# First stage of a gated cross-attention and expert kernel: tokens turned in 32x32 blocks on VectorE and moved by GpSimd's transfers instead of turned on TensorE

**Profile.** How to read it: one execution, slowest core, us unless ns; L and a number is a source line. 1 busy time by engine, 2 the same in 40 slices (tenths; PEclk the granted TensorE clock), 3 DMA queues, 4 the chain that set the end, 5 groups by cost and what they waited for, 6 DMA issues and landing times.

```text
span 1485.9 us, 24374 instructions
## 1 busy us (share of the span) xinstructions
PE 1416.6 (95%) x8624; PEld 1253.0 (84%) x8624; DVE 1041.1 (70%) x1682; ACT 785.9 (53%) x2029; POOL 191.1 (13%) x200
## 2 busy tenths in 40 slices
PE   7999988999999999999999999999998899989885
PEld 6888887999999899999899999899997588888774
DVE  4422238777788777787877787887787587656657
ACT  4212226555566555566655566655555445767660
POOL 0000000000000000000000000000026124777740
PEclk9999999999999999999999999999999999999998
DMA  8576555344454433463443365444324206876419
GB/s 264 156 231 170 142 198 157 123 135 125 149 179 146 139 121 121 161 180 127 142 150 118 123 179 167 133 136 138 119 90 144 99 1 211 258 252 212 150 29 339
DMA packets 189622, 230.98 MB, mean 155 GB/s; under 512 B 22675, under 2 KB 123063, under 8 KB 185418
## 3 DMA queue, kind: packets, MB, share of 16 engines
q1 hardware_dynamic: 179530, 212.77, 45.3%
q0 software_dynamic: 9984, 16.82, 3.5%
HBM read 161.85 MB, written 83.36 MB: 165 GB/s over the span
## 4 chain that ended last, share of the span: by engine, by line
PE 67%; DVE 6%; ACT 5%; issue 3%; DMA 2%; another core or an unknown queue 2%; SPq 0%; ACTq 0%; POOL 0%; DVEq 0%; POOLq 0%
PE ps_q L84 8%; PE ps_y L84 8%; PE ps_y L86 7%; PE ps_y L85 7%; PE ps_q L85 7%; PE ps_q L86 7%; PE ps_s L1082 5%; PE bank L84 3%; PE bank L86 3%; PE bank L85 2%; PE ps_s L1084 2%; PE ps_o L84 2%; PE ps_o L86 2%; PE ps_o L85 2%
## 5 line engine op out<-in xcount | busy, mean ns | idle before, releaser
L84 PE MATMUL ps_q<-xt,wq_hi 128*128 128x256 f32 x1024 | 296.3, 289 | 2.3 <-PEq L119 1.7
L85 PE MATMUL ps_q<-xt,wq_lo 128*128 128x256 f32 x1024 | 289.4, 283 | 0.0
L86 PE MATMUL ps_q<-xt,wq_hi 128*128 128x256 f32 x1024 | 289.4, 283 | 0.0
L903 ACT ACTIVATE s_sb<-s_sb,nmax 128x128 f32<-128x128 f32 x512 | 200.5, 394 | 148.5 <-DVE nmax L991 148.5
L84 PE MATMUL ps_y<-wo_hi,o_hi 128*128 128x512 f32 x512 | 204.6, 400 | 7.2 <-DVE wo_lo L935 3.6
L86 PE MATMUL ps_y<-wo_lo,o_hi 128*128 128x512 f32 x512 | 203.5, 398 | 0.0
L85 PE MATMUL ps_y<-wo_hi,o_lo 128*128 128x512 f32 x512 | 202.6, 396 | 0.0
L84 PEld LDWEIGHTS ps_q<-xt,wq_hi 128*128 128x128 f32 x1024 | 195.2, 191 | 2.9 <-issue 2.1
L85 PEld LDWEIGHTS ps_q<-xt,wq_lo 128*128 128x128 f32 x1024 | 195.8, 191 | 0.0
L86 PEld LDWEIGHTS ps_q<-xt,wq_hi 128*128 128x128 f32 x1024 | 195.6, 191 | 0.0
L883 ACT ACTIVATE o_hi<-ps_o 128x512 fp32r<-128x512 f32 x128 | 76.1, 595 | 183.2 <-PE ps_o L86 183.0
(11 more groups left out here) (261 smaller groups left out, 3160.2 us busy)
## 6 DMA issues: line engine op xcount, KB each, us to landing
xt<-x_scratch SPq DMA_DIRECT2D x32, 1024.0 KB, 5.6
p_table<-p_blocks SPq DMA_DIRECT2D x128, 256.0 KB, 2.0
p_lo<-p_table SPq DMA_DIRECT2D x512, 64.0 KB, 2.1
w_raw<-in_L_ffn_ew SPq DMA_DIRECT2D x93, 256.0 KB
v_full<-v_out SPq DMA_DIRECT2D x64, 128.0 KB, 2.6
k_full<-k_out SPq DMA_DIRECT2D x16, 512.0 KB, 2.8
w_raw<-in_L_xattn_Wq SPq DMA_DIRECT2D x16, 512.0 KB, 5.9
kt_raw<-k_full SPq DMA_DIRECT2D x32, 256.0 KB, 2.8
```

What stands on the lines that cost most here:

```text
L84: pe.matmul(out, w_hi, x_hi, start=first, stop=False)
L85: pe.matmul(out, w_lo, x_hi, start=False, stop=False)
L86: return pe.matmul(out, w_hi, x_lo, start=False, stop=last)
L903: last = act.activation(s_sb[:, i], s_sb[:, i], ACT.Exp, bias=nmax[:, i:i + 1], accum_out=sums[:, i:i + 1])
```

**Old kernel.**

| | us |
|---|---|
| median of 3 runs | 1467.69 (1464.2 to 1468.52) |
| span of the profiled execution | 1485.9 |
| stage one in it (to the start of the last K copy) | 200.8 |
| TensorE busy in it, by the page | 1416.6 (95%) |
| VectorE, ScalarE, GpSimd busy | 1041.1, 785.9, 191.1 |

**Computes.**

```python
x = x + tanh(g_xattn[0]) * xattn(layernorm(x), ctx_4096, Wq, Wk, Wv, Wo)
x = x + tanh(g_ffn[0]) * ffn(layernorm(x), ...)
...
hidden_states = concatenate([context, latents], axis=1)   # x and context: (32, 64, 512)
q = (latents @ Wq)                                        # Wq: (512, 4096)
k = (hidden_states @ Wk)                                  # Wk, Wv: (512, 512)
v = (hidden_states @ Wv)
```

**Modification.** The context and x of octet 0 are turned on TensorE as before. For octets 1 to 3 TensorE turns nothing. VectorE turns each unit in 32x32 blocks (`turn`, into `blocks`), and GpSimd issues 16 transfers for each source of an octet (`move`), each of 64 KB from 32 partitions of `blocks` to 32 partitions of `turned`, in runs of 512 bytes. ScalarE and VectorE split from `turned` instead of `ps_t` (`tok_turned`, `tok_turned_low`). There is one `blocks` and one `turned`, used in turn by context and x.

The order moves too. The context of the next octet is loaded one octet earlier, in four transfers, and turned in front of the K copies (for octet 1 inside octet 0's V phase). The context's split of the next octet stands behind K copies 1 and 2, and behind it the turning of x (`turn_x`). The split of x stands in the next octet, behind its second V copy on ScalarE. The statistics of the last eight tiles of x move from octet 0 to octet 1. All octets take the units in octet 0's order: four of context, then four of x. The weights' and late x's semaphores are merged.

```diff
+        blocks = b.sb("blocks", [P, 4, C, 4, 32])
+        turned = b.sb("turned", [P, C, 4, 4, 32])
...
             for o in range(OCTETS):
                 for u in range(UNITS):
-                    if u == 7 and o + 1 < OCTETS:
-                        sp.wait_ge(transposed, UNITS * o + 7)
-                        sp.dma_start(ctx_raw[:, 0], ctx_v[o + 1][:, 0]).then_inc(ctx_in[0], 16)
-                        sp.dma_start(ctx_raw[:, 1:4], ctx_v[o + 1][:, 1:4]).then_inc(ctx_in[1], 16)
+                    if o == 0 and u == 3:
+                        sp.wait_ge(transposed, 4)
+                        load_ctx(1)
+                    if o and u == 6 and o + 2 < OCTETS:
+                        sp.wait_ge(blocks_made, blocks_by(o + 1, 0))
+                        load_ctx(o + 2)
...
+                if o == 0:
+                    sp.wait_ge(blocks_made, blocks_by(1, 0))
+                    load_ctx(2)
...
+            def move(o, src):
+                pool.wait_ge(blocks_made, blocks_by(o, src))
+                if src or o > 1:
+                    pool.wait_ge(tok_lo_made, UNITS * o + 4 * src)
+                for i in range(4):
+                    for j in range(4):
+                        pool.dma_start(turned[32 * j:32 * j + 32, :, i].rearrange("p c t s -> p c (t s)"),
+                                     blocks[32 * i:32 * i + 32, j].rearrange("p c t s -> p c (t s)")
+                                     ).then_inc(moved, 16)
+            for o in range(1, OCTETS):
+                move(o, 0)
+                move(o, 1)
...
+            def tok_turned(o, u):
+                src, i = unit(u)
                 if u == 0 and o >= 2:
                     act.wait_ge(x_stored[o % 2], 64)
+                act.wait_ge(moved, moves_by(o, src))
+                act.activation(tok_part(tok_hi[o % 2], u), turned_part(u), ACT.Copy).then_inc(tok_hi_made, 1)
...
             for o in range(OCTETS):
                 for u in range(UNITS):
-                    if u + 1 < UNITS:
-                        tok(o, u + 1)
+                    if o == 0 and u + 1 < UNITS:
+                        tok(u + 1)
...
+                    if o and u == 1:
+                        for late in range(4, UNITS):
+                            tok_turned(o, late)
+                    if o == 1 and u == 4:
+                        std_of(8, TILES)
                 if o == 0:
                     std_of(4, 8)
                 if o + 1 < OCTETS:
-                    tok(o + 1, 0)
+                    for u in range(4):
+                        tok_turned(o + 1, u)
...
+            def turn(o, u):
+                src, t = unit(u)
+                if t == 0 and (src or o > 1):
+                    dve.wait_ge(moved, moves_by(o, src) - 256)
+                if src:
+                    dve.wait_ge(normed_made, 4 * o + t + 1)
+                else:
+                    dve.wait_ge(ctx_in[1], 16 + 64 * o)
+                tile = normed[t % 2][:] if src else ctx_raw[:, t, :]
+                dve.transpose(blocks[:, :, :, t, :], tile.rearrange("p (c j r) -> p j c r", c=C, j=4)
+                              ).then_inc(blocks_made, 1)
...
+                if u == 6:
+                    turn_ctx(1)
...
+                    for u in range(4, UNITS):
+                        tok_turned_low(o, u)
+                    if o + 1 < OCTETS:
+                        turn_ctx(o + 1)
+                        if o == 1:
+                            rstd_of(8, TILES, 3)
+                        normalise(4 * o + 4)
+                        normalise(4 * o + 5)
                 for job in range(UNITS):
                     k_copy(o, job)
...
+                    if o + 1 < OCTETS and job in (1, 2):
+                        tok_turned_low(o + 1, 2 * job - 2)
+                        tok_turned_low(o + 1, 2 * job - 1)
+                    if o + 1 < OCTETS and job == 2:
+                        turn_x(o + 1)
...
-                    if u + 1 < UNITS and not (o == 0 and u == 0):
-                        transposes(o, u + 1)
+                    if o == 0 and 0 < u < UNITS - 1:
+                        transposes(u + 1)
                     v_job(o, u)
...
-                    if o + 1 < OCTETS and job == 5:
-                        transposes(o + 1, 0)
                     k_job(o, job)
```

More of the change, by code:

```diff
@@ L142, in stage_one @@
         ps_k = [b.ps(f"ps_k{i}", [P, 512]) for i in range(2)]
-        x_in = [b.sem(f"x_in{i}") for i in range(OCTETS)]
+        gates_in = b.sem("gates_in")
+        late_in = b.sem("late_x_in")
+        x_in = [b.sem(f"x_in{i}") for i in range(2)] + [late_in] * (OCTETS - 2)
         ctx_in = [b.sem(f"ctx_in{i}") for i in range(2)]
-        kv_in = [b.sem(f"kv_in{i}") for i in range(4)]
-        gates_in = b.sem("gates_in")
+        kv_in = [b.sem(f"wv_in{i}") for i in range(2)] + [b.sem("wk_in")] * 2
         consts_made = b.sem("consts_made")
@@ L167, in stage_one @@
         x_stored = [b.sem(f"x_stored{i}") for i in range(2)]
+        blocks_made = b.sem("blocks_made")
+        moved = b.sem("moved")
         x_v = a["x"].rearrange("b s d -> (b s) d").rearrange("(o i p) d -> o p i d", i=4, p=P)
@@ L173, in stage_one, with unit, blocks_by, moves_by @@
         UNITS = 8
-        def unit(o, u):
-            return (u // 4, u % 4) if o == 0 else (u % 2, u // 2)
+        ctx_rows = a["ctx_4096"].rearrange("b s d -> (b s) d").rearrange("(o i t s) d -> o t i s d", i=4, t=4, s=32)
+        def unit(u):
+            return u // 4, u % 4
+        def blocks_by(o, src):
+            return UNITS * (o - 1) + 4 * src + 4
+        def moves_by(o, src):
+            return 256 * (2 * (o - 1) + src + 1)
+        def turned_part(u):
+            src, i = unit(u)
+            return turned[:, :, :, i, :] if src else turned[:, :, i].rearrange("p c t s -> p c (t s)")
+        def tok_part(buf, u):
+            src, i = unit(u)
+            part = buf[:, src, :, i * P:(i + 1) * P]
+            return part.rearrange("p c (i s) -> p c i s", i=4) if src else part
         def half_of(w, piece):
@@ L214, in _ @@
                                      v_out[u % 4][64 * bb:64 * bb + 64]).then_inc(v_stored[u % 4], 16)
-                    if u in (5 if o == 0 else 4, 7):
+                    if u in (5, 7):
                         half = u // 7
@@ new lines, in _ @@
+            for u in range(UNITS):
+                if u + 1 < UNITS:
+                    tok_low(u + 1)
+                if u == 1:
+                    dve.wait_ge(x_in[0], 16)
+                    stats_of(0, 4)
+                if u == 2:
+                    rstd_of(0, 4, 1)
+                    normalise(0)
+                    normalise(1)
+                if u in (4, 5):
+                    normalise(u - 2)
+                if u in (5, 6):
+                    split_low(u - 3, wk_lo, wk_hi)
+                if u == 6:
+                    turn_ctx(1)
+                if u >= 4:
+                    if u == 4:
+                        dve.wait_ge(x_in[1], 16)
+                    stats_of(u, u + 1)
@@ L400, in _, with transposes @@
             pe.wait_ge(consts_made, 4)
-            def transposes(o, u):
-                src, i = unit(o, u)
-                n = UNITS * o + u
+            def transposes(u):
+                src, i = unit(u)
                 if src == 0:
-                    pe.wait_ge(ctx_in[min(i, 1)], 16 * (o + 1))
+                    pe.wait_ge(ctx_in[min(i, 1)], 16)
                 else:
-                    pe.wait_ge(normed_made, 4 * o + i + 1)
-                if n >= 2:
-                    pe.wait_ge(tok_lo_made, n - 1)
+                    pe.wait_ge(normed_made, i + 1)
+                if u >= 2:
+                    pe.wait_ge(tok_lo_made, u - 1)
                 tile = normed[i % 2] if src else ctx_raw[:, i, :]
```

92 lines of the change are left out of this document (42 added, 50 removed).

**Outcome.** The kernel now needs 0.61% more time.

The changed kernel is **slower**: 1473.37 us (median of six runs, 1471.9 to 1476.51) against 1464.38 us for the kernel before beside it (six runs, 1461.45 to 1468.52), ratio 1.0061 with a 95% interval of 1.0045 to 1.0077, or 9.0 us. The forecast was 1465.6, no difference that can be told. The profiled execution of the changed kernel took 1474.64 us, its span is 1472.9. The span of 1485.9 shown of before is that of an execution whose third stage ran long, so spans are not subtracted here; stage one is, by the time at which stage two starts.

A forecast was written before the change was run, and what follows sets the result against it. TensorE's own work was taken to bound stage one. Transposes removed and waits added, -11.8 + 4.9 + 2.8 + 2.0 = -2.1 us, gave 1467.7 - 2.1 = 1465.6, no difference that can be told; the range was 1462 to 1490.

The forecast's parts named there:

- the landing behind the move's last issue in octet 0: Octet 0, first move: its data taken to be there 2.5 us behind the last issue, so at 49.9.
- octet 1's context: Its load in octet 0 there by about 31, needed at 34.4; if late, first wait up to 4 us longer.
- Transposes, -11.8: Octets 1 to 3 lose the transposes of 24 units on TensorE, 0.49 us each: 11.8 us won.
- Transfers, 0.65 us, bounds 0.5 and 1.33: GpSimd's price for each of a move's 16 transfers: 0.65 us, 10.4 in all.
- The comparison with the gates: GpSimd's plain transfers, 0.73 and 0.58 us, taken as the price of a move's, both in 128 pieces.
- First wait, 4.9: Octet 0: K job 4, due at 47.5, waits 4.9 us for K copy 2, which ends at 52.4.
- Job 5 of octet 0, 2.8, with half the clock hidden under it: K job 5 waits 2.8 us for K copy 3; job 4's extra 2.7 at half clock costs nothing.
- 1.0 each in octets 1 and 2: K job 5 waits 1.0 us for K copy 3 in each of these octets, 2.0 in all.
- the 2.6 us of room for the moved context: Octet 1: moved context copied at 91.6, asked for by VectorE at 94.2; transfers may cost 0.81 before it waits.
- Moving as the bound: Rival, slower: from about 0.8 us a transfer the two moves of an octet outlast TensorE; 1487 to 1516; chance 0.37.
- a late landing only: Rival, no change: landing of 5.8 us, sum +2.6, 1470.3; chance 0.48 together with the forecast.
- The 1.1 us that the prediction gives for such a pair: Octet 0: two normalisations on VectorE beside the first move lock GpSimd out, adding 1.1 us to the first wait.

The follow-up runs named there:

- e6: Changed kernel, context load cut by partitions, x's turnings spread behind K copies 2 to 4, octet 2's context and octet 0's later x stores behind K copy 3; stage two 199.38.
- e8: Changed kernel with only octet 2's context load and the second half of octet 0's x stores put behind K copy 3 of octet 0; ratio 1.0072 to the kernel before.
- e1: Changed kernel with the contexts of octets 1 to 3 loaded by groups of 32 partitions, not by tiles; ratio 1.0054 to the kernel before.
- e10: Changed kernel, context cut by partitions, octet 1's loaded earlier, other loads later, x's turnings spread, moved x taken behind the third V copy; 1456.12 us, ratio 0.9943.
- e5: Changed kernel with context load cut by partitions, x's turnings spread behind K copies 2 to 4, and octet 2's context loaded behind K copy 3; stage two at 204.98.

**Why the prediction was wrong.**

**The step that failed** is the landing behind the move's last issue in octet 0. The prediction took 2.5 us, "near the first" of its bounds 1.5 and 5.8, since V's stores land in 2.6 in the median of the stage. It measured 6.7, beyond the upper bound. A median over 64 stores is not the price of the stretch from 40 to 55 us, where the change itself puts octet 2's context beside x's stores and the move; e6 and e8 show that with 2 MB less there it is 2.0 and 1.9 us.

**The second term that was mis-sized** is octet 1's context, "there by about 31", with up to 4 us more as a bound. It came at 38.3. The load was taken at the 6.4 us of the old one, cut by 128 partitions; the new cut has a quarter of the rate, and e1 gave those 3 us back.

Both together, K copy 2: forecast to end at 52.4, it ended at 59.0. A start 1.1 us later, 2.8 of a late context, 4.2 of a late landing, less 1.7 for quicker transfers (0.55 us each against 0.65) make 6.4 of the 6.6.

Between the forecast (-2.1) and the start of stage two (+6.5) lie 8.6 us: 5.6 in octet 0's K phase (13.3 against 4.9 + 2.8), 1.1 before it, 1.8 in octets 1 and 2 (3.8 against 2.0). Of the 2.5 us between +6.5 and the +9.0 of the times, 1.2 are seen at the start of stage two; the rest is not placed.

Point by point:
- *Transposes, -11.8*: right, 11.7 by the phases.
- *Transfers, 0.65 us, bounds 0.5 and 1.33*: 0.548; the side was wrong but small. The comparison with the gates held, though not at 128 pieces: the traces count 64 packets for the two gates and 512, of 2 KB, for sixteen transfers of a move, 32 for each.
- *First wait, 4.9*: 8.57, and 1.40 for K copy 0, which the prediction didn't have: the turning stands in front of the K copies too.
- *Job 5 of octet 0, 2.8, with half the clock hidden under it*: right. K job 5 followed K job 4 at 64.5 without a wait, and the half clock took the 2.7.
- *1.0 each in octets 1 and 2*: 1.10 and 1.07 idle. But the 2.6 us of room for the moved context was gone: in octets 1 and 2 VectorE stood 1.19 and 1.16 us for it behind K copy 1, though K job 4 did not wait for that, and a V copy that ScalarE held back cost another 0.77.
- *Moving as the bound*: no. It had the largest chance on the slow side, and the slow side came by another way; "a late landing only", which was put at +2.6, was the right mechanism, mis-sized. The time lies inside the range only because that rival had stretched it.

What decided is thus not what the transfers cost GpSimd but what they meet in the DMA engines. Where a landing enters a wait, its bounds should come from the stretch in which it will run, with the change's own traffic added to the share that the trace shows there: 0.53 from 40 to 60 us before, but 0.97 from 36 to 46:

```profile
36.00:46.00 10.00, 10.00 (x46) 8.29 (x45) 3.58 (x8) 0.78 (x2) 0.00 (x0) 1.00 0.97 297
```

**What to carry to other kernels.**

Work moved from an engine to DMA was paid here by the landing of the last transfer, and that by what else was issued in the same microseconds: list the transfers around it, and put those that nobody waits for behind the one that somebody does. Most fixes here uncovered the next queue, and only the version in which the loads, stores and moves had been given an order (e10, 0.57% faster, some 8 us) gained most of what the transposes had cost. See also how a new load is cut: here loads of the same kind ran at 98 or at 374 GB/s by their cut.

**What the runs showed of the hardware.**

- A load whose outermost source dimension is four ran at 98 GB/s at a DMA share of 0.26, loads over 128 partitions together at 374 at 1.0.
- A move inside SBUF (32 packets of 2 KB a transfer) costs the DMA engines more than a load. From 64 to 74 us of the changed kernel its 1.04 MB took 49.7% of 16 engines, 5.0 us of all of them; the loads from 8 to 18 us took 2.7 us for each MB.

```profile
q0 software_dynamic: 496, 1.04, 49.7%
```

- Plain GpSimd transfers of 64 KB in a row are issued every 0.54 us in the changed kernel, and none takes more than 0.71. Beside the first move VectorE ran two normalisations, from 42.98 to 44.10 us, and the transfers still started 0.54 us apart. The 1.1 us that the prediction gives for such a pair don't show.
- TensorE's clock stayed at full (2.4 GHz) through an idle stretch of 2.80 us (e6) and was at half (1.2 GHz) when one of 6.85 ended (e5). In e8 it was still at full in a wait of 3.78 us and fell when the jobs ran again:

```profile
52.00:56.00 4.00, 0.34 (x2) 0.00 (x0) 1.83 (x4) 2.49 (x6) 0.00 (x0) 1.00 0.15 37
56.00:58.00 2.00, 1.88 (x7) 1.55 (x8) 1.96 (x5) 1.48 (x3) 0.00 (x0) 0.86 0.02 4
58.00:60.00 2.00, 2.00 (x6) 1.45 (x5) 1.96 (x4) 0.00 (x0) 0.00 (x0) 0.50 0.00 0
```
